# Hyena mixer and mixture of experts in one kernel: tap rows per partition, constant products in TensorE's waits, a rounded output bias, another order

### Which function is being tuned?

```python
# x: 8 x 256 x 128 (2048 tokens of 128)
up = (layernorm(x) @ w_in + b_in).transpose(0, 2, 1)      # 3 x 128 channels
uc = depthwise_conv(up, sf_w, 3 taps, causal) + sf_b
x0, x1, v = split(uc, 3)
k = implicit_filter(...)                                  # 3 sine layers of 64, then @ f_wout, times a decay
v = v * x1
y = irfft(rfft(v, 512) * rfft(k, 512))[..., :256] + v * filt_bias
o = (y * x0).transpose(0, 2, 1) @ w_out + b_out
x = x + layernorm(o)
xf = layernorm(x)
gates = top-2 of softmax(xf @ router_w + router_b), renormalised        # 4 experts
ffn = sum over experts of gate * ((silu(xf @ w1[e]) * (xf @ w3[e])) @ w2[e])   # 128 -> 512 -> 128
x = x + layernorm(ffn)
```

### What does the change do?

The tap rows were one row of 3x384 numbers in DRAM, broadcast to all partitions by one load. Now DRAM holds them for every partition, and two loads bring them: the two thirds for x1 and v in the old place of the queue, the third for x0 behind kfwd. The tap matrices for x1 and v are made by three operations, that for x0 by a fourth. b_out is kept once, not four times, and added by two fp32r products (its rounded part and the rest) in place of one fp32 product. A tile of ones is multiplied into a bank that is free at that time, as often as IDLE says ahead of a stage. The four small rows share one semaphore, some filter banks are exchanged, x1 comes ahead of v, the logits of chunk 0 go from the first part into step 0, and most places of the tables move by a step or less.

```diff
-PE_FIRST = [..., ("filter taps", 0), ("v", 0), ("x1", 0), ...
-    ("xf T", 0), ("logits", 0), ("x0", 1)]
+PE_FIRST = [..., ("filter taps", 0), ("x1", 0), ("v", 0), ...
+    ("xf T", 0), ("x0", 1)]
...
+IDLE = {("filter layer 0", 0): 2, ("filter layer 1", 0): 3, ("filter layer 2", 0): 6, ("conv bias", 0): 3,
+        ("filter taps", 0): 1, ("y clear", 0): 4, ("o bias", 0): 1, ("x1", 1): 5, ("v", 1): 11, ("xf T", 0): 9}
 PE_AT = {
-    0: {},
+    0: {"logits": (0, 1)},
...
-            sp.dma_start(tap_rows_sb[:].rearrange("p k c -> p (k c)"),
-                         tap_rows.broadcast_to([P, 9 * P])).then_inc(ld["tap_rows"], 16)
+            sp.dma_start(tap_rows_sb[:], tap_rows[:, :, P:3 * P]).then_inc(ld["tap_rows"], 16)
             sp.dma_start(ident_sb[:], ident).then_inc(ld["ident"], 16)
             sp.dma_start(decay_sb[:], decay).then_inc(ld["decay"], 16)
             sp.dma_start(kfwd_sb[:], kfwd).then_inc(ld["kfwd"], 16)
+            sp.dma_start(tap_rows_x0_sb[:], tap_rows[:, :, 0:P]).then_inc(ld["tap_rows_x0"], 16)
...
+            nc.gpsimd.memset(idle_x.bitcast(F32), 1.0).then_inc(idle_set, 1)
...
-                    nc.gpsimd.tensor_tensor(tap_mats[:, k], w_in_sb[:], tap_rows_sb[:, k],
+                    nc.gpsimd.tensor_tensor(tap_mats[:, k, P:3 * P], w_in_sb[:, P:3 * P], tap_rows_sb[:, k],
                                             ALU.mult).then_inc(tap_mat_done, 1)
+                if stage == "tap matrix x0":
...
+                    nc.gpsimd.tensor_tensor(tap_mats[:, :, 0:P], w_in_sb[:, 0:P].unsqueeze(1).broadcast_to([P, 3, P]),
+                                            tap_rows_x0_sb[:], ALU.mult).then_inc(tap_x0_done, 1)
...
-                    nc.tensor.matmul(ps_a[:], ones_row[:], bout_c[:].rearrange("p t d -> p (t d)"),
+                    nc.tensor.matmul(ps_a[:], ones_row_r[:], bout_hi[:].unsqueeze(1).broadcast_to([1, TILES, P]),
                                      start=True, stop=False)
+                    nc.tensor.matmul(ps_a[:], ones_row_r[:], bout_lo[:].unsqueeze(1).broadcast_to([1, TILES, P]),
+                                     start=False, stop=False)
...
+            def idle_products(count):
+                if count:
+                    pe.wait_ge(idle_set, 1)
+                for _ in range(count):
+                    nc.tensor.matmul(ps_h3[1][:], idle_x[:, 0:P], idle_x, start=True, stop=True)
             for stage, c in PE_FIRST:
+                idle_products(IDLE.get((stage, c), 0))
                 hyena(c, stage)
```

More of the change, by code:

```diff
@@ L61 @@
 PE_FIRST = [("filter layer 0", 0), ("filter layer 1", 0), ("filter layer 2", 0), ("conv bias", 0), ("xn T", 0),
-    ("filter taps", 0), ("v", 0), ("x1", 0), ("filter even", 0), ("filter odd", 0), ("v T", 0), ("x0", 0), ("even", 0),
+    ("filter taps", 0), ("x1", 0), ("v", 0), ("filter even", 0), ("filter odd", 0), ("v T", 0), ("x0", 0), ("even", 0),
     ("odd", 0), ("y clear", 0), ("xn T", 1), ("inverse", 0), ("o bias", 0), ("o proj", 0), ("x1", 1), ("v", 1),
-    ("xf T", 0), ("logits", 0), ("x0", 1)]
+    ("xf T", 0), ("x0", 1)]
@@ L65 @@
 ACT_FIRST = [("w_in hi", 0), ("filter sin 0", 0), ("filter sin 1", 0), ("split 0", 0), ("split 1", 0),
[L66 to L77, removed]
-PE_AT = {
-    0: {},
-    1: {"v T": (1, 1), "even": (3, 0), "odd": (3, 0), "o bias": (4, 0), "inverse": (5, 1), "o proj": (7, 1),
[5 rows of a table removed]
+    ("router hi", 0), ("split 2", 0), ("filter sin 2", 0), ("xnT hi", 0), ("split 3", 0), ("split 4", 0),
@@ new lines @@
+    ("b_out hi", 0), ("split 5", 0), ("x1", 0), ("split 6", 0), ("filter spectrum", 0), ("split 7", 0), ("v fold", 0),
+    ("split 8", 0), ("split 9", 0), ("xnT hi", 1), ("split 10", 0), ("y fold", 0), ("x1", 1), ("v", 1),
+    ("split 11", 0), ("xfT hi", 0)]
+DVE_FIRST = [("set-up", 0), ("filter layer 0", 0), ("w_in lo", 0), ("x moments", 0), ("filter layer 1", 0),
+    ("x norm", 0), ("filter layer 2", 0), ("x moments", 1), ("w_out centre", 0), ("filter fold", 0), ("router lo", 0),
+    ("x norm", 1), ("vx", 0), ("b_out lo", 0), ("x moments", 2), ("filter spectrum", 0), ("v fold", 0), ("even", 0),
+    ("odd", 0), ("odd sum", 0), ("x norm", 2), ("xnT lo", 1), ("gated", 0), ("o moments", 0), ("x moments", 3),
+    ("o + x", 0), ("x1", 1), ("x1 norm", 0), ("xfT lo", 0), ("v", 1)]
@@ new lines @@
+POOL_FIRST = [("x rstd", 0), ("tap bias", 0), ("tap matrix 0", 0), ("tap matrix 1", 0), ("tap matrix 2", 0),
+    ("tap matrix x0", 0), ("x rstd", 1), ("split 0", 0), ("split 1", 0), ("x rstd", 2), ("split 2", 0), ("split 3", 0),
+    ("split 4", 0), ("even sum", 0), ("o rstd", 0), ("split 5", 0), ("x1 rstd", 0), ("x rstd", 3), ("split 6", 0),
+    ("split 7", 0), ("split 8", 0), ("split 9", 0), ("vx", 1), ("exp", 0), ("split 10", 0)]
+IDLE = {("filter layer 0", 0): 2, ("filter layer 1", 0): 3, ("filter layer 2", 0): 6, ("conv bias", 0): 3,
+        ("filter taps", 0): 1, ("y clear", 0): 4, ("o bias", 0): 1, ("x1", 1): 5, ("v", 1): 11, ("xf T", 0): 9}
@@ L88 @@
+PE_AT = {
+    0: {"logits": (0, 1)},
+    1: {"v T": (1, 1), "odd": (2, 1), "even": (2, 1), "o bias": (3, 1), "inverse": (5, 1), "o proj": (7, 1),
[5 rows of a table added]
 }
 ACT_AT = {
-    0: {"split 11": (0, 0)},
-    1: {"x0": (0, 1), "v fold": (1, 2), "y fold": (5, 1), "xfT hi": (11, 0)},
-    2: {"xnT hi": (14, 1), "x1": (15, 2), "v": (16, 1), "x0": (16, 2), "v fold": (20, 1), "y fold": (24, 2),
+    0: {},
+    1: {"x0": (0, 1), "v fold": (1, 0), "y fold": (5, 1), "xfT hi": (11, 2)},
+    2: {"xnT hi": (14, 0), "x1": (14, 2), "v": (15, 2), "x0": (16, 2), "v fold": (19, 2), "y fold": (24, 0),
@@ L93 @@
         "xfT hi": (31, 0)},
-    3: {"xnT hi": (32, 2), "x1": (33, 2), "v": (35, 0), "x0": (36, 0), "v fold": (38, 0), "y fold": (40, 1),
-        "xfT hi": (47, 0)},
+    3: {"xnT hi": (33, 0), "x1": (33, 1), "v": (34, 1), "x0": (35, 0), "v fold": (37, 0), "y fold": (40, 1),
+        "xfT hi": (46, 2)},
 }
 DVE_AT = {
[L98 to L107, removed]
+    0: {"logits": (0, 2), "gates": (6, 0)},
@@ new lines @@
+    1: {"v fold": (1, 0), "x0": (1, 0), "odd": (1, 0), "even": (1, 1), "odd sum": (2, 0), "gated": (5, 0),
+        "o moments": (6, 0), "o + x": (8, 0), "x1 norm": (9, 1), "xfT lo": (10, 2), "logits": (12, 2),
+        "gates": (14, 2)},
+    2: {"xnT lo": (13, 1), "x1": (14, 2), "v": (15, 0), "v fold": (18, 2), "x0": (19, 0), "odd": (19, 1),
+        "odd sum": (20, 0), "even": (20, 2), "gated": (24, 0), "o moments": (28, 2), "o + x": (29, 0),
+        "x1 norm": (30, 1), "xfT lo": (31, 0), "logits": (32, 2), "gates": (35, 2)},
@@ L108 @@
+    3: {"x norm": (13, 1), "xnT lo": (32, 2), "x1": (33, 1), "v": (34, 0), "v fold": (36, 2), "even": (37, 2),
+        "odd": (38, 0), "odd sum": (38, 1), "x0": (38, 1), "gated": (40, 1), "o moments": (41, 2), "o + x": (42, 2),
+        "x1 norm": (44, 1), "xfT lo": (45, 1), "logits": (48, 2), "gates": (53, 2)},
 }
 POOL_AT = {
-    0: {},
-    1: {"even sum": (2, 2), "o rstd": (7, 0), "x1 rstd": (9, 0), "exp": (13, 1)},
-    2: {"vx": (18, 1), "even sum": (21, 0), "o rstd": (28, 2), "x1 rstd": (30, 1), "exp": (33, 0)},
@@ L113 @@
-    3: {"vx": (35, 2), "even sum": (37, 2), "o rstd": (42, 0), "x1 rstd": (43, 1), "exp": (49, 2)},
+    0: {"split 11": (0, 0)},
+    1: {"even sum": (2, 0), "o rstd": (6, 2), "x1 rstd": (10, 0), "exp": (14, 0)},
+    2: {"vx": (16, 1), "even sum": (21, 2), "o rstd": (28, 1), "x1 rstd": (30, 1), "exp": (32, 1)},
+    3: {"vx": (35, 1), "even sum": (38, 0), "o rstd": (42, 2), "x1 rstd": (43, 2), "exp": (50, 1)},
 }
@@ L148, in build @@
         inv_sb = sb("inv_sb", [P, 4, P])
-        tap_rows_sb = sb("tap_rows_sb", [P, 3, 3 * P])
+        tap_rows_sb = sb("tap_rows_sb", [P, 3, 2 * P])
+        tap_rows_x0_sb = sb("tap_rows_x0_sb", [P, 3, P])
         bias_rows_sb = sb("bias_rows_sb", [3, 3, 3 * P])
         valid_sb = sb("valid_sb", [3, CHUNK])
-        bout_sb = sb("bout_sb", [1, TILES, P])
+        bout_sb = sb("bout_sb", [1, P])
         tap_mats = sb("tap_mats", [P, 3, 3 * P])
@@ L155, in build @@
         ones_row = sb("ones_row", [1, P])
+        ones_row_r = sb("ones_row_r", [1, P], F32R)
+        bout_hi = sb("bout_hi", [1, P], F32R)
+        bout_lo = sb("bout_lo", [1, P], F32R)
         zeros_row = sb("zeros_row", [1, BPC * P])
@@ L163, in build @@
         w_out_sum = sb("w_out_sum", [P, 1])
-        bout_c = sb("bout_c", [1, TILES, P])
-        bout_sum = sb("bout_sum", [1, TILES])
+        bout_c = sb("bout_c", [1, P])
+        bout_sum = sb("bout_sum", [1, 1])
         router_sb = sb("router_sb", [P, NEXP])
@@ L231, in build @@
         hid_lo = sb("hid_lo", [P, 4, CHUNK], F32R)
+        idle_x = hid_lo[:, 3]
         fpos, fwhole, fpart, fh = (hid[:, i // 2, (i % 2) * SEQ:(i % 2 + 1) * SEQ] for i in range(4))
@@ L252, in build @@
         ld_x = [sem(f"ld_x{c}") for c in range(NCH)]
-        ld = {k: sem(f"ld_{k}") for k in ("cols", "fbias", "fz", "fmats", "decay", "ident", "tri",
```

(74 more changed lines are left out.)

### Where does the old version spend its time?

The page is one execution under the profiler, slowest core; times in us unless marked ns, Lnnn a source line. Parts: engine busy times, 40 slices in busy tenths (PEclk is TensorE's granted clock), DMA queues, the critical chain, the costliest instruction groups (busy, mean ns, idle before and its releaser), DMA issues.

```text
span 244.5 us, 3248 instructions
## 1 busy us (share of the span) xinstructions
PE 211.3 (86%) x941; PEld 159.9 (65%) x941; DVE 179.5 (73%) x463; ACT 118.5 (48%) x216; POOL 124.5 (51%) x113
## 2 busy tenths in 40 slices
PE   1169997549979999999999989989989999999960
PEld 0034465428748868788878857868678788878830
DVE  3267278775885796979786577796989686997764
ACT  3034243243524455775664454575545645576521
POOL 3357063388954267746953563938545646300221
PEclk9999999555999999999999999999999999999995
DMA  6981205010000000000010000000010000010001
GB/s 163 362 262 39 54 13 161 0 43 0 0 1 4 1 0 0 3 0 0 1 38 8 0 0 0 4 1 0 17 29 0 0 0 4 0 43 0 1 3 43
DMA packets 9277, 7.93 MB, mean 32 GB/s; under 512 B 926, under 2 KB 7589, under 8 KB 9260
## 3 DMA queue, kind: packets, MB, share of 16 engines
q1 hardware_dynamic: 8944, 7.48, 10.0%
q10 hardware_dynamic: 316, 0.24, 0.6%
HBM read 6.67 MB, written 1.05 MB: 32 GB/s over the span
## 4 chain that ended last, share of the span: by engine, by line
PE 59%; DVE 12%; issue 10%; POOL 8%; DMA 5%; ACT 3%; SPq 0%; DVEq 0%; ACTq 0%; POOLq 0%
PE ps_eo L560 5%; PE ps_eo L562 5%; PE ps_eo L561 5%; DMA tap_rows_sb<-in_tap_rows 3%; PE ps_h3a L560 3%; PE ps_h3b L560 3%; PE ps_h1a L560 3%; PE ps_h3a L562 2%; PE ps_h1a L562 2%; PE ps_h3a L561 2%; PE ps_h1a L561 2%; PE ps_h1b L560 2%; PE ps_et L569 2%; POOL ew_lo L499 2%; PE ps_h3b L562 2%
## 5 line engine op out<-in xcount | busy, mean ns | idle before, releaser
L536 POOL TENSOR_TENSOR hid_lo<-hid,hid_hi 128x512 fp32r<-128x512 f32 x36 | 48.3, 1346 | 39.3 <-ACT hid_hi L973 39.0
L973 ACT ACTIVATE hid_hi<-hid 128x512 fp32r<-128x512 f32 x64 | 40.2, 628 | 20.5 <-DVE hid L1290 20.4
L968 ACT ACTIVATE silu<-ps_h1a 128x512 f32<-128x512 f32 x32 | 19.1, 596 | 31.0 <-PE ps_h1a L562 31.0
L1290 DVE TENSOR_TENSOR hid<-ps_h3a,silu 128x512 f32<-128x512 f32 x32 | 22.0, 687 | 12.6 <-PE ps_h3a L562 10.3
L1290 DVE TENSOR_TENSOR hid<-ps_h3b,silu 128x512 f32<-128x512 f32 x32 | 22.0, 686 | 10.8 <-ACT silu L968 5.2
L560 PE MATMUL ps_eo<-hid_hi,ew_hi 128*128 128x512 f32 x64 | 26.4, 413 | 1.5 <-DVE hid_lo L1296 1.4
L548 POOL TENSOR_TENSOR acc<-acc,weighted 128x512 f32<-128x512 f32 x11 | 14.2, 1292 | 25.9 <-DVE weighted L1279 25.8
L968 ACT ACTIVATE silu<-ps_h1b 128x512 f32<-128x512 f32 x32 | 19.1, 596 | 13.7 <-PE ps_h1b L562 13.2
L562 PE MATMUL ps_eo<-hid_lo,ew_hi 128*128 128x512 f32 x64 | 25.2, 394 | 0.0
L561 PE MATMUL ps_eo<-hid_hi,ew_lo 128*128 128x512 f32 x64 | 25.2, 393 | 0.0
L1296 DVE TENSOR_TENSOR hid_lo<-hid,hid_hi 128x512 fp32r<-128x512 f32 x28 | 21.3, 761 | 0.1
(11 more groups left out here) (199 smaller groups left out, 515.4 us busy)
## 6 DMA issues: line engine op xcount, KB each, us to landing
ew_sb<-in_w SPq DMA_DIRECT2D x12, 256.0 KB, 4.7
x_sb<-in_x SPq DMA_DIRECT2D x4, 256.0 KB, 4.7
out_x<-acc_n SPq DMA_DIRECT2D x3, 256.0 KB, 2.3
tap_rows_sb<-in_tap_rows SPq DMA_DIRECT2D x1, 576.0 KB, 8.3
kfwd_sb<-in_kfwd SPq DMA_DIRECT2D x1, 512.0 KB, 8.8
decay_sb<-in_decay SPq DMA_DIRECT2D x1, 256.0 KB, 8.0
fwd_sb<-in_fwd SPq DMA_DIRECT2D x1, 256.0 KB, 9.0
inv_sb<-in_inv SPq DMA_DIRECT2D x1, 256.0 KB, 9.2
```

Of the source, the lines that this page charges most:

```text
L536: nc.gpsimd.tensor_tensor(hid_lo[:, (g - 1) % 4], hid[:, (g - 1) % 2], hid_hi[:, (g - 1) % 4].bitcast(F32), ALU.subtract).then_inc(hid_lo_ ...
L968: nc.scalar.activation(silu[:, g % 2], ps_h1[g % 2][:], ACT.Silu).then_inc(silu_done, 1)
L973: nc.scalar.activation(hid_hi[:, (g - 1) % 4], hid[:, (g - 1) % 2], ACT.Copy).then_inc(hid_hi_done, 1)
L1290: nc.vector.tensor_tensor(hid[:, g % 2], ps_h3[g % 2][:], silu[:, g % 2], ALU.mult).then_inc(hid_done, 1)
```

### What were the times without the change?

| | |
|---|---|
| Time, median of 3 runs | 247.34 us (244.73 to 248.66) |
| Profiled execution, its own time | 246.31 us |
| Profiled execution, span | 244.5 us |
| Mean granted TensorE clock | 0.952 |
| TensorE busy | 211.3 us, 86% |
| VectorE busy | 179.5 us, 73% |
| ScalarE busy | 118.5 us, 48% |
| GpSimd busy | 124.5 us, 51% |

### Did it help?

New time over old: 0.9462, so faster.

The kernel after takes 236.75 us (median of 4 runs, 233.24 to 240.29), beside 247.76 us for the kernel before on the same chip. The ratio is 0.9462, 95% interval 0.9297 to 0.9627. The profiled execution took 233.7 us, its span is 231.9 us.

What follows compares the result with a forecast made beforehand. One chunk's chain through all engines up to 57.6 us, then 64 steps with TensorE busy almost throughout: 247.3 - 3.5 - 1.8 - 2.5 - 1.9 + 0.9 = 238.5, taken as 239.5 us since steps also wait for other engines; range 235.0 to 244.8.

Steps and rivals of the forecast that it cites:

- The smaller tap load and new order: nothing counted.: Tap-row load and moved places of the tables: the forecast gave them no gain in its sum.
- The clock at the start: Before filter layer 2: twelve constant products bring full clock by about 16 us; saves 2 and 1.8 us, less 0.7.
- x1 ahead of v, 0.6 us: First projections: putting x1 ahead of v takes its 0.6 us copy off the chain.
- The start's terms: Start of the chain: bias products 2 us, v 1.8, less 0.7 for fillers, plus x1's copy 0.6; taken as 3.5.
- The logits off the chain, 1.8 us: Before the steps: the logits leave the chain, 54.31 to 56.15 us, saving 1.8 us.
- Their return in step 0: In the steps: the logits come back at full clock, adding 0.9 us.
- The clock ahead of the steps and in the first of them, 2.5 us: 25 fillers hold the clock: x0 of chunk 1 takes 0.7 not 1.49 us, some 12 step products 0.23 each; 2.5 saved.
- The output bias, 1.9 us over three chunks: In the steps: two rounded products of 0.23 us replace one fp32 of 1.09; 0.6 less per chunk, 1.9 in all.
- Fillers that overrun at the half clock, the way to 253 us: Slow case: clock stays half, 25 fillers take 11.5 us against about 5.6 idle; 253 us. Slower given 0.06.
- the 2 us of later waits: Slow case: later waits caused by the new order add up to 2 us more.

### Why the forecast had the direction and missed the size

The main cause of the measured 5.4% is the load of the tap rows, together with what it meets. With the tap rows in two loads of short runs (contiguous stretches of 1,024 and 512 bytes in place of 4,608), the filter weights, a load on the other queue that the change does not touch, landed 5.1 us after their issue instead of 8.1. That gives 3.0 of the 3.3 us by which the second filter layer starts earlier (10.85 us instead of 14.17). With the tap load alone put back as before, all else new, the kernel took 242.07 us (ratio to before 0.9866), where the changed kernel has the ratio 0.9462 and executions of 233.2 and 233.7 us: 8.4 us hang on the load, more by the ratios. In the spans it is 9.0 us, all of it ahead of the 64 steps: 2.7 because filter layer 1 starts later, 2.6 because VectorE's work on it falls into GpSimd's 5 us of bias and tap operations, 3.1 because TensorE, having stood idle for 2.8 us, runs its fillers and bias products at the half clock, and 0.6 behind that.

The new order matters for this. In the changed kernel two of VectorE's three operations on filter layer 1 come ahead of GpSimd's bias and tap operations, and only the third meets them (1.16 us instead of 0.43; it took 1.24 in the kernel before). With the load put back but GpSimd told to wait until VectorE has done its three operations, the kernel took 237.52 us: 4.55 us of the 8.4 go with the collision of the two engines and what follows from it, less what the weights gave by landing 0.8 us earlier in that run's profile. With the new loads alone in the old kernel nothing was gained that can be measured (0.9981, 0.9934 to 1.0029): filter layer 1 started 2.5 us earlier, but the third operation then took 2.60 us. No run changed the order alone, so its own worth stays open.

Beside this, the constant products hold TensorE's clock: without them the changed kernel took 238.89 us, about 5 us more. The interval of the changed kernel's ratio (0.9297 to 0.9627) is about 4 us to either side, so the direction of these differences is firmer than their size.

Point by point:

- **"The smaller tap load and new order: nothing counted."** This is the step that failed. The forecast looked for the load's worth in the tap matrices, which have slack, and not at what else was in flight. The profile before had the clue: filter layer 1 ended an idle time of 6.30 us "<-DMA filt_mats_sb", a load of 192 KB that took 8.1 us to land. TensorE's work in the first part hangs on it, and the forecast began its chain behind it, at the bias products. It also took VectorE's operation times for given, though in the kernel before one that takes 0.43 us in other places took 1.24 at 12.34 us, while GpSimd was at work. The runs showed in its place: the load landed the weights 3.0 us earlier, and putting it back cost 8.4 us.
- **The clock at the start (2 us of bias products, 1.8 of the first projection, less 0.7 for fillers).** The mechanism held, the size was too large. From filter layer 2 to the first projection it takes 7.34 us instead of 8.75, fillers included, and the pair of projections, from the start of the first to the transposes of v, 7.45 instead of 8.73: 2.7 us together, where 3.1 were counted. Without the constant products the two stretches took 8.75 and 7.71, so 1.7 of the 2.7 us are theirs; the other 1.0 came without them, as the first projection took 3.52 us instead of 4.54. Fillers alone were not enough: with the old load TensorE stood idle from 13.4 to 16.1 us in spite of them, and the same bias product took 2.07 us instead of 1.12.
- **x1 ahead of v, 0.6 us.** This term failed too. In both kernels TensorE makes the two filter products between the second projection and the transposes of v, and these transposes start 1.8 us after the first of them (25.64 against 23.86 us; before, 31.65 against 29.86). The copy of x1, at 30.07 us before, was already hidden behind that work, so taking it away moved nothing there. The start's terms also add up to 3.7, of which the forecast took 3.5.
- **The logits off the chain, 1.8 us.** Held. From the transposes of xf to the first step it takes 3.22 us instead of 5.78, 2.56 less. Even without the constant products it takes 4.0, 1.8 less, which is the logits alone. Their return in step 0 takes 0.81 us, from 49.74 to 50.55, where 0.9 was counted.
- **The clock ahead of the steps and in the first of them, 2.5 us.** Right in kind, a little small: without the constant products the stretch from the transposes of xf to the first step took 4.00 us instead of 3.22, and the steps and the end 185.9 us instead of 183.6, 3.1 together. The parts that the forecast named add up to 3.6, of which it took 2.5. The granted clock was 0.50 from 48 to 54 us there and 1.00 with them.
- **The output bias, 1.9 us over three chunks.** Too large. From the start of its products to the work right behind them it takes 0.62 us (109.57 to 110.19) instead of 1.05 (124.74 to 125.79 before), 0.43 less; three times that is 1.3. It was not run alone.
- **Fillers that overrun at the half clock, the way to 253 us.** It did not come: the eleven ahead of v of chunk 1 took 2.71 us, 0.25 each, and no idle time is left ahead of that projection, where 2.51 us were. They ran some 0.4 us too long: VectorE had read the bank by 41.80 us, and the projection began at 42.30. The terms named for this way add up to 252.7 us, and 254.7 with the 2 us of later waits.

Filter layer 2 begins 3.3 us earlier, which nothing in the forecast counted; the other 9.3 of the 12.6 us are near the 8.8 that its terms sum to. That is in part luck: the terms for the start and the output bias were too large, while 0.5 us between the transposes of v and those of xf, and what the moved places of the tables are worth in the steps, were not counted and not run alone. The 8.4 us that hang on the load are partly the same microseconds: with the old load the rest of the change was worth only 1.3%, as the later weights then sent VectorE's work into GpSimd's, and the fillers did not close the gap. The steps themselves do not depend on the load: they and the end took 183.5 us with it put back and 183.6 without.

The length of the runs is the likelier reason for the early landing, not a proven one. In the four kernels with two tap loads of short runs (384 KB of them ahead) the filter weights landed 4.6 to 5.3 us after issue, in the four with one load of 576 KB in runs of 4,608 bytes 6.7 to 8.1. Whether DRAM holds one row or 128 made no difference (233.5 us and 4.6 us of landing with one row, in a single execution). But every kernel with long runs also moves 192 KB more ahead, by estimate 0.5 to 0.8 us; no run kept the bytes and changed the length alone. The Trainium skill, "DMA: Bandwidth & Descriptors", section "Queues, rings and completion order", states that each DMA engine takes turns between the queues it has work for, a packet at a time. By that rule the weights' packets wait for longer ones where the tap load has long runs; the landing times above agree in direction, and no run here shows the turns themselves.

For the collision the Trainium skill, "SBUF — State Buffer", section "Who interferes with whom", has the rule: VectorE's second pair of SBUF ports is GpSimd's too, whichever starts first keeps it, and the other is blocked, not slowed; an operation with at most one SBUF input outside the two-port modes is free of it. The trace agrees: 2.99 us against 0.29 for the scalar operation within SBUF, 1.10 against 0.43 for the one with two SBUF inputs, and 0.55 against 0.54 for the one that reads PSUM. The scalar operation has one SBUF input, so by that rule it must be in a two-port mode, which the trace does not name. And the wait went on past a single instruction of GpSimd: the 2.99 us lasted from one of its operations over the three behind it.

### What carries over to other kernels?

When a load is cut or moved, look at every load that is in flight with it, and at what waits for those; the longest idle time at the head of the chain names the load that counts. Where VectorE and GpSimd both work within SBUF and an operation takes a multiple of its usual time (here 2.6 to 10 times), look whether the other engine is at work, and put the one that the chain needs first. The order of arrival isn't sure when both wait for loads: beside the same tap load the filter weights landed 7.0, 7.8 and 8.1 us after issue in three kernels. A semaphore then fixes the order. Constant products held TensorE's clock through waits of one to three microseconds at a cost of at most some tenths of one, but they did not bridge the gap of 2.8 us that the rest of the chain opened behind six of them.

### What did the runs show of the hardware?

- VectorE did not get in between GpSimd operations that follow each other closely. A scalar operation that takes 0.29 us began at 11.43 us, in one GpSimd operation, and ended at 14.42, after three more had run from 12.08 to 14.17. The four operations on the norm of x, 1.11 us when alone, took 5.45 us beside GpSimd's run from 11.51 to 16.65. Even operations on 3 partitions (the bias rows) hold VectorE up: in the changed kernel an operation of 0.43 us took 1.16 at 9.10 us, beside one of GpSimd's from 8.98 to 9.97.
- In the kernel before the profile gives a granted clock of 1.00 from 18 to 30 us, while the six records at 22.92 us took 4.54 us and the same six behind them 2.74, and the bias product at 15.29 us took 2.07 us where it takes 1.12 in the changed kernel. In these traces the time of the same product was the surer sign of the half level.
- With one tap load per partition in long runs, 1.6 us of a load's landing went with a first step 8.3 us later (56.61 against 48.34 us), and nearly all of it was still there at the end (span 240.1 us against 231.9).
